# Head of a four-layer graph network on 8 cores: layers 0 and 1 rebuilt, filler matmuls added

### What is the reference?

```python
# layer 0: gated mix of neighbourhood and own projection
norm = (adj.sum(-1) + 1e-6) ** -0.5
f_hom = (adj @ ((x @ theta) * norm)) * norm
f_het = x @ W_h
gate = sigmoid(x @ W_t + b_t)
x1 = layernorm(x + elu(gate * f_hom + (1 - gate) * f_het))
# layer 1
h = (1 + eps) * x1 + adj @ x1
x2 = layernorm(x1 + relu(h @ W1 + b1) @ W2 + b2)
# layer 2: 1x1 convolution, 17-tap convolution over the nodes, messages by exp(-distance), a GRU
x3 = layernorm(x2 + gru(concat(conv_branch(x2), exp(-dist(x2)) @ relu(x2 @ w_msg.T + b_msg)), x2))
# layer 3: attention of 8 heads, masked where adj is 0, with a bias from adj
out = layernorm(x3 + attention(x3, adj) @ W_o.T)
```

### Which lines change?

The first loads are split and reordered (theta, xT, adj, adjT of graph 0, then the rest). Layer 0 has two projections, one for theta and one for W_h and W_t, each in a PSUM bank of its own; VectorE adds the bias to the gate's half only, ScalarE copies the other, GpSimd takes x - 1. In layer 1 the transposes of x1 are replaced by products with the identity times 1 + eps, summed into the aggregate's bank. Three-pass products wait for the low part only ahead of the third pass. Fillers (78 products of zeros, 256 columns each) stand in TensorE's program at six places of the head. The orders of all engines' programs are changed in many places; those of the head are shown.

```diff
+            def keep_busy(count):
+                pe.wait_ge(ready["zeros"], 1)
+                for _ in range(count):
+                    pe.matmul(lc[:, 0:N], c1_hi[:, 0:P], c1_hi[:, 0:N], start=True, stop=True)
@@ gin_aggregate
-                turn(node, lambda t: x1[:, n, t], "x1_pT")
                 pe.wait_ge(loaded["adjT"][n], 16)
                 for k in range(T):
-                    last = pe.matmul(node[:, N:2 * N], x1[:, n, k], adjT_in[:, n, k], start=k == 0, stop=k == T - 1)
+                    pe.matmul(node[:, N:2 * N], x1[:, n, k], adjT_in[:, n, k], start=k == 0, stop=False)
+                for t in range(T):
+                    last = pe.matmul(node[:, N + t * P:N + (t + 1) * P], x1[:, n, t], eye_eps[:], start=False, stop=t == T - 1)
@@ front projections
-                    pe.matmul(score[t][:, 0:3 * D], xT_in[:, g, t * P:(t + 1) * P], const("w0"), start=True, stop=True
+                    last = pe.matmul(score[0][:, t * D:(t + 1) * D], xT_in[:, g, t * P:(t + 1) * P], const("w0", 0, D), start=True, stop=True)
+                    last = pe.matmul(het_bank(g)[:, lo:lo + 2 * D], xT_in[:, g, t * P:(t + 1) * P], const("w0", D, 2 * D),
+                                     start=True, stop=True)
@@ embed; the same way in gates_conv, gates_near, keys, queries
+                pe.wait_ge(ready["x2T"], n + 1)
+                product_hi(lb[:, 0:N], "conv1", 0, x2T_hi[:, n % 2])
+                product_hi(lc[:, 0:N], "wse", 0, x2T_hi[:, n % 2])
                 pe.wait_ge(ready["x2T_lo"], n + 1)
-                product(lb[:, 0:N], "conv1", 0, (x2T_hi[:, n % 2], x2T_lo[:, n % 2])).then_inc(ready["conv1_p"], 1)
-                product(lc[:, 0:N], "wse", 0, (x2T_hi[:, n % 2], x2T_lo[:, n % 2])).then_inc(ready["se_p"], 1)
+                product_lo(lb[:, 0:N], "conv1", 0, x2T_lo[:, n % 2]).then_inc(ready["conv1_p"], 1)
+                product_lo(lc[:, 0:N], "wse", 0, x2T_lo[:, n % 2]).then_inc(ready["se_p"], 1)
@@ TensorE's order
-            front_project(0)
+            keep_busy(18)
+            project_hom(0)
+            keep_busy(22)
+            project_het(0)
             front_aggregate(0)
-            front_project(1)
+            project_het(1)
+            project_hom(1)
+            keep_busy(21)
+            front_aggregate(1)
             gin_aggregate(0)
-            front_aggregate(1)
+            keep_busy(4)
             gin_hidden(0)
-            front_project(2)
+            keep_busy(7)
             gin_out(0)
+            project_hom(2)
+            project_het(2)
             front_aggregate(2)
+            keep_busy(6)
             turn_x2(0)
@@ VectorE's order
             gin_out(0)
-            front_het(2, 1)
+            split_weights(0)
+            gate_bias_row(2)
             gin_norm(0)
-            split_weights(0)
             front_norm(1)
+            front_mix(2)
+            split_x2T(0)
@@ ScalarE: hT is a copy; VectorE's gin_sum is gone
-                act.activation(x1T[:], node[:, 0:N], ACT.Copy).then_inc(ready["x1T"], 1)
+                act.activation(hT[:], node[:, N:2 * N], ACT.Copy).then_inc(ready["hT"], 1)
-                dve.scalar_tensor_tensor(out=hT[:], in0=x1T[:], scalar=one_eps[:], in1=node[:, N:2 * N], op0=ALU.mult,
-                                         op1=ALU.add).then_inc(ready["hT"], 1)
@@ SyncE's order
+            load_consts(0, D, "w0_hom")
             load("xT", xT_in[:, 0], xT[0], 0)
-            load_consts(0, START["ident"], "w0_const")
             load_adj(0)
+            load_adjT(0)
+            load_consts(D, START["ident"], "w0_het")
             load_consts(START["ident"], LAYER_START, "front_const")
             load_x(0)
-            load_adjT(0)
             load_graph(1)
```

More of the change, by code:

```diff
@@ L117, in gnn_stack_kernel @@
         hom_in = sb("hom_in", [P, 2, T, D])
-        gate_het = sb("gate_het", [P, 2, T, 2 * D])
+        eye_eps = sb("eye_eps", [P, P])
+        gate_pre = sb("gate_pre", [P, T, D])
+        het = sb("het", [P, 2, T, D])
         gate_tanh = sb("gate_tanh", [P, 2, T, D])
@@ L195, in gnn_stack_kernel, with het_bank @@
         att = bank("att_bank")
+        def het_bank(g):
+            return (score[1], att)[g % 2]
         def score_bank(a, h):
@@ L353, in _ @@
             layer_norm(0, 0)
+            front_less1(1)
+            residual_bias(0)
             degree_norm(2)
-            residual_bias(0)
+            front_less1(2)
             layer_norm(0, 1)
@@ L359, in _ @@
             split_conv2(1)
+            degree_norm(3)
+            front_less1(3)
+            residual_bias(1)
             split_conv2(2)
-            degree_norm(3)
-            residual_bias(1)
             split_conv2(3)
@@ L414, in front_hom, with front_het @@
                 act.wait_ge(ready["norm"], g + 1)
+                act.wait_ge(ready["hom_p"], g + 1)
                 wait(act, "agg0", g - 1)
                 for t in range(T):
[L417 to L426, removed]
+                    act.activation(hom_in[:, g % 2, t], score[0][:, t * D:(t + 1) * D], ACT.Copy, scale=norm[:, g, t:t + 1]).then_inc(ready["hom_in"], 1)
             def front_gate(g):
-                act.wait_ge(ready["gate_het"], T * (g + 1))
+                act.wait_ge(ready["gate_pre"], g + 1)
                 wait(act, "gated", g - 1)
-                act.activation(gate_tanh[:, g % 2], gate_het[:, g % 2, :, D:2 * D], ACT.Tanh, scale=0.5).then_inc(ready["gate_tanh"], 1)
+                act.activation(gate_tanh[:, g % 2], gate_pre[:], ACT.Tanh, scale=0.5).then_inc(ready["gate_tanh"], 1)
+            def front_het(g):
+                act.wait_ge(ready["gate_pre"], g + 1)
+                wait(act, "mixed", g - 1)
+                by_tile = het_bank(g)[:].rearrange("p (t c) -> p t c", t=T)
+                act.activation(het[:, g % 2], by_tile[:, :, 0:D], ACT.Copy).then_inc(ready["het"], 1)
             def front_exp(g):
@@ L583, in _ @@
             front_gate(2)
+            front_het(2)
+            degree(3)
+            keep_x2T(0)
             split_conv2(0)
@@ L586, in _ @@
             split_conv2(2)
-            keep_x2T(0)
-            degree(3)
-            keep_x1T(1)
+            keep_hT(1)
+            front_exp(2)
             conv1_out(0)
+            hidden(1)
             split_conv2(3)
             squares(0)
-            hidden(1)
             round_factors(0)
-            front_exp(2)
+            messages(0)
+            front_het(3)
             nearness(0)
-            front_hom(3)
-            messages(0)
             conv_out(0)
             round_nmpT(0)
-            front_gate(3)
+            front_hom(3)
             reset_gate(0)
@@ L635, in _ @@
             keep_x2T(2)
-            seed(0, 6)
+            seed(0, 7)
+            candidate(1)
+            conv1_out(2)
             update_gate(1)
-            candidate(1)
-            seed(0, 7)
-            conv1_out(2)
+            squares(2)
             exponentials(0, 4)
-            squares(2)
-            round_factors(2)
             exponentials(0, 5)
@@ L650, in _ @@
             keep_turned(0, 6)
-            round_keys(1)
-            messages(2)
             seed(1, 0)
             round_queries(1)
+            round_factors(2)
+            round_keys(1)
             seed(1, 1)
+            conv_out(2)
+            keep_values(1)
+            keep_sums(0)
+            exponentials(1, 0)
+            seed(1, 2)
+            keep_hT(3)
             nearness(2)
[L657 to L660, removed]
             seed(1, 3)
-            keep_x1T(3)
-            keep_sums(0)
+            messages(2)
+            hidden(3)
+            exponentials(1, 1)
+            seed(1, 4)
             keep_turned(1, 0)
-            exponentials(1, 1)
-            hidden(3)
-            seed(1, 4)
             seed(1, 5)
@@ L671, in _ @@
             keep_turned(1, 1)
+            reset_gate(2)
             exponentials(1, 3)
+            keep_x2T(3)
             keep_turned(1, 2)
-            reset_gate(2)
-            keep_x2T(3)
+            candidate(2)
             keep_oT(0)
             update_gate(2)
-            candidate(2)
             conv1_out(3)
             squares(3)
+            seed(1, 6)
+            seed(1, 7)
             round_factors(3)
             exponentials(1, 4)
-            seed(1, 6)
-            seed(1, 7)
             exponentials(1, 5)
@@ L687, in _ @@
             nearness(3)
+            keep_turned(1, 5)
             keep_x3T(2)
@@ L701, in _ @@
             seed(2, 3)
+            reset_gate(3)
             exponentials(2, 0)
-            reset_gate(3)
+            candidate(3)
+            update_gate(3)
+            seed(2, 4)
+            keep_sums(1)
+            keep_values(2)
+            seed(2, 5)
             exponentials(2, 1)
[L705 to L708, removed]
             keep_turned(2, 0)
-            seed(2, 5)
+            keep_oT(1)
             exponentials(2, 2)
-            keep_values(2)
-            keep_oT(1)
```

(174 more changed lines are left out.)

162 lines of the change are left out of this document (79 added, 83 removed).

### Where does the old version spend its time?

One profiled execution on the slowest core, in us unless ns is written; L12 is line 12 of the kernel. 1 busy time (PEld: TensorE's weight loads), 2 busy tenths in 40 slices (PEclk: granted clock), 3 DMA queues, 4 the chain that ended last, 5 costly groups with the idle time before them and its releaser, 6 DMA issues.

```text
span 158.5 us, 3088 instructions; the slowest of 8 cores (153.1 to 158.5 us)
## 1 busy us (share of the span) xinstructions
PE 130.8 (83%) x1009; PEld 110.3 (70%) x1009; DVE 118.0 (74%) x393; ACT 107.2 (68%) x252; POOL 52.2 (33%) x80
## 2 busy tenths in 40 slices
PE   0654696669989999999999999999999889698730
PEld 0251585359989898887899789999878567376410
DVE  5028457979968888979886677998778995998441
ACT  3234428719155758999998899898988958299300
POOL 0052324883052201021510272112001199992202
PEclk9999559978999999999999999999999987999985
DMA  4799980000000000000000000000100000100101
GB/s 98 201 311 307 360 275 27 0 0 6 0 0 0 4 0 0 0 2 4 0 0 4 0 4 4 2 0 0 37 0 0 0 4 2 33 0 0 39 0 33
DMA packets 5664, 6.96 MB, mean 44 GB/s; under 512 B 400, under 2 KB 5264, under 8 KB 5520
## 3 DMA queue, kind: packets, MB, share of 16 engines
q1 hardware_dynamic: 5648, 6.77, 14.0%
HBM read 6.24 MB, written 0.52 MB: 43 GB/s over the span
## 4 chain that ended last, share of the span: by engine, by line
PE 62%; DVE 18%; ACT 5%; issue 5%; DMA 3%; POOL 3%; SPq 1%; POOLq 1%; DVEq 0%
PE layer_bank_b L1295 14%; PE turn_bank L1430 6%; PE score_bank L1410 5%; PE att_bank L1447 4%; DMA adj_in<-in_adj 3%; PE node_bank L1253 3%; DVE x L802 2%; PE turn_bank L1230 2%; PE node_bank L1245 2%; PE node_bank L1211 2%; DVE stats L794 2%; DVE weights L992 2%; PE node_bank L1260 2%; PE layer_bank_a L1326 2%; ACT weights L546 2%
## 5 line engine op out<-in xcount | busy, mean ns | idle before, releaser
L546 ACT ACTIVATE weights<-weights,lowest 128x256 f32<-128x256 f32 x64 | 28.5, 502 | 3.4 <-DVE lowest L992 3.4
L1430 PE MATMUL turn_bank<-consts,weights 128*128 128x128 f32 x112 | 18.0, 285 | 2.2 <-ACT weightsT L554 1.6
L291 POOL TENSOR_SCALAR var_eps<-moments 128x2 f32<-128x2 f32 x16 | 3.7, 232 | 42.3 <-DVE moments L797 42.0
L992 DVE CUSTOM_DVE_ANT_0 weights<-score_bank,mask 128x256 f32<-128x256 f32 x44 | 16.3, 417 | 1.5 <-issue 0.8
L1430 PEld LDWEIGHTS turn_bank<-consts,weights 128*128 128x128 f32 x112 | 13.3, 146 | 4.1 <-ACT weights L546 1.9
L538 ACT ACTIVATE score_bank<-adj_in,minus_we 128x512 f32<-128x512 f32 x22 | 14.7, 690 | 0.0
L554 ACT ACTIVATE weightsT<-turn_bank 128x512 f32<-128x512 f32 x20 | 11.9, 595 | 1.6 <-PE turn_bank L1430 1.3
L1220 PE MATMUL score_bank<-consts,xT_in 128*128 128x384 f32 x16 | 8.2, 651 | 5.2 <-DMA consts<-in_packed 5.2
L293 POOL TENSOR_TENSOR rstd<-var_eps,minus_half 128x2 f32<-128x2 f32 x16 | 12.0, 747 | 1.3
L323 POOL TENSOR_TENSOR edge<-edge,mask 128x512 f32<-128x512 f32 x10 | 11.9, 1195 | 0.8
L347 POOL TENSOR_TENSOR n_plus_x<-nT,x2T 128x256 f32<-128x256 f32 x4 | 3.4, 858 | 24.2 <-ACT nT L505 24.2
(11 more groups left out here) (212 smaller groups left out, 399.8 us busy)
## 6 DMA issues: line engine op xcount, KB each, us to landing
weightsT<-in_conv SPq DMA_DIRECT2D x1, 1088.0 KB, 13.6
adj_in<-in_adj SPq DMA_DIRECT2D x4, 256.0 KB, 7.7
adjT_in<-in_adjT SPq DMA_DIRECT2D x4, 256.0 KB, 8.4
consts<-in_packed SPq DMA_DIRECT2D x1, 960.0 KB, 10.7
consts<-in_packed SPq DMA_DIRECT2D x1, 576.0 KB, 8.7
xT_in<-in_xT SPq DMA_DIRECT2D x4, 128.0 KB, 7.8
x_in<-in_x SPq DMA_DIRECT2D x4, 128.0 KB, 8.4
out<-result SPq DMA_DIRECT2D x4, 128.0 KB, 1.8
```

Source lines behind the costliest of these rows:

```text
L546: act.activation(cols, cols, ACT.Exp, bias=lowest[:, h, t:t + 1], scale=-1.0).then_inc(ready["weight"], 1)
L992: dve.tensor_tensor_reduce(out=weights[:, h % GH, cols], in0=score_bank(a, h)[:, cols], in1=bias[:, cols], scale=1.0, scalar=HUGE, op0=ALU ...
L1430: last = pe.transpose(turn_bank(a, h)[:, k * N + t * P:k * N + (t + 1) * P], weights[:, h % GH, t * N + k * P:t * N + (k + 1) * P], const( ...
```

### How long did it take before?

| | us |
|---|---|
| median of 3 runs (lowest, highest) | 159.3 (158.6, 160.62) |
| the profiled execution, its time | 160.25 |
| its span on the slowest core (core 4) | 158.5 |
| TensorE busy on that core | 130.8 |
| VectorE busy | 118.0 |
| ScalarE busy | 107.2 |
| GpSimd busy | 52.2 |

### What did the forecast say?

It took TensorE, busy 78.4 of 80 us from about 40 to 120 us on the slowest core, as the bound. 159.3 - 4.5 (clock) - 2 (head) + 1 (filler delay) = 153.8, with late waits 153.5 us, range 150 to 157.5.

### What happened to the run time?

Run time went down by 3.5%.

| | before | after |
|---|---|---|
| median (lowest, highest), us | 159.16 (158.6, 160.62), 4 runs | 153.75 (153.19, 154.72), 4 runs |
| span of the slowest core in the profiled execution | 158.5 | 152.1 |
| span of the fastest core | 153.1 | 149.9 |

The ratio is 0.9653, with a 95% interval of 0.9571 to 0.9735: 5.4 us less by the medians. The profiled execution of the changed kernel took 153.95 us.

A forecast was written before the change was run, and what follows sets the result against it.

The forecast's parts named there:

- The clock and the fillers: In the head, filler matmuls keep TensorE busy so cores keep their clock: minus 4 to 5 us on the slowest core.
- 1 us of delay: In the head, 78 fillers at 0.12 us each are 9.4 us, nearly all in gaps; 1 us counted as delay.
- The condition of the term: If the cores keep their clock in the head, core 4 comes to about core 6's 153.2 us.
- The change hardly shortens the saturated work, so the end moves by as much as the head gives: From about 40 to 120 us TensorE's work stays nearly as long; only an earlier start from the head moves the end.
- The rebuilt head brings 2 us: Chain of graph 0: one copy for hT, first split ahead of the norm, embed on the high part; 2 us kept.
- The path to the other side: In the head, half of 16.4 us of low-clock fillers on the path: about 161 us; no chance of its own given.
- clock term: In the head, fillers keep the clock on the slowest core: 4.5 us less in the sum.
- head term: Shorter chain of graph 0 in the head: estimated 2 to 3 us, 2 us kept in the sum.
- late-wait term: Later waits for low parts bring a little, taking the forecast from 153.8 to 153.5 us.

### Why was the prediction right in its time and wrong in half of its sum?

It gave 153.5 us, in a range of 150 to 157.5, and the kernel took 153.75 us. The main cause of the measured 5.4 us is a pair: the filler matmuls and the late waits, by which a three-pass product waits for the low part of its operand only ahead of its last pass. Without the fillers the changed kernel took 156.46 us (0.9821 of before, against 0.9653), without the late waits 156.70 us (0.9844), and without both 159.54 us (1.0037), which is no gain. 0.0168 and 0.0191 of 159.4 us (before, as it ran beside them) are 2.7 and 3.0 us, together 5.7 us. The intervals of the single ratios are about 1% to either side, so each of the two differences is uncertain by some 2.2 us. The mean span of all cores over all executions is steadier and says the same: 150.4 us changed, 152.7 without the fillers, 153.4 without the late waits, 155.6 without both, 155.4 before.

The pair was not tried by itself in the kernel before. One at a time it gained 0.0129 by fillers and 0.0130 by late waits there. If these add up they give 0.9741, an estimate, and the 0.0088 to the measured 0.9653, 1.4 us, would come from the rebuilt layers and orders in company with the pair.

**The clock and the fillers: right in kind, somewhat too large.** The prediction said that filler matmuls keep the clock and bring 4.5 us on the slowest core, less 1 us of delay. They brought 2.7 us in the changed kernel, and 2.1 us (0.9871) when they alone were put into the kernel before; by the mean span 2.3 and 2.0 us. In the kernel before, core 4's granted clock between 15 and 25 us went from 0.66 to 1.00, from a level that mixes 1.2 and 2.4 GHz to 2.4 GHz throughout. The fillers also did what the prediction didn't have: the first projection of graph 0 took 2.93 us before, at the low clock of the start that the rows of granted clock don't show, and 1.69 us behind 18 fillers.

The condition of the term was that the cores keep their clock, so that the slowest one comes to the 153.2 us of core 6. It was not met. With fillers alone core 2 had 0.83 between 15 and 25 us, and the slowest core ended at 155.0 us. The slowest core of the changed kernel (152.1 us, the fastest 149.9) has 0.83 between 25 and 35 us, after 2.4 us in which TensorE waited ahead of the aggregate of graph 2. Nor was core 6 free of the low clock, although its 1.00 in one stretch suggests it. It had 0.89 and 0.83 in the stretches on either side:

```profile
0.00:15.00 15.00, 6.96 (x16) 3.32 (x16) 6.76 (x22) 5.44 (x17) 3.59 (x14) 0.89 0.83 238
...
25.00:35.00 10.00, 8.64 (x47) 7.03 (x46) 9.53 (x16) 6.51 (x17) 7.60 (x7) 0.83 0.02 7
```

With the fillers it ended at 151.0 us, so the whole field moved (the mean span by 2.0 us) rather than the slowest core closing up to a fixed fastest one. Core 6's own loss, taken alone, would have made the term too small; what made it too large is the slowest of eight, which still loses its clock.

What TensorE did before the clock was low does not sort the cores by itself. On core 4 it was busy 6.99 of the first 15 us in the kernel before, and 0.66 followed; with fillers 11.47 us, and 1.00 followed. But on core 2 it was busy 11.44 us with fillers, and 0.83 followed. The Trainium skill, in "TensorE: Matmul & The Clock Gate", section "What's actually happening", says that the throttled clock is the default and that activity lifts it. The start agrees, with 0.23 us for each of the first 18 fillers and 0.12 us for later ones, and so does core 4; why core 2 lost its clock stays open. Core 4 before, then cores 4 and 2 with fillers:

```profile
0.00:15.00 15.00, 6.99 (x16) 4.04 (x16) 6.32 (x21) 5.06 (x15) 2.56 (x11) 1.00 0.80 225
```

```profile
0.00:15.00 15.00, 11.47 (x63) 10.03 (x64) 6.21 (x20) 5.05 (x15) 2.53 (x11) 1.00 0.81 205
...
0.00:15.00 15.00, 11.44 (x64) 9.77 (x64) 6.76 (x22) 5.07 (x15) 3.05 (x12) 1.00 0.80 213
```

**The change hardly shortens the saturated work, so the end moves by as much as the head gives: this step failed.** The first half is nearly true of TensorE's products and says nothing of its waits. TensorE of the slowest core sat idle 1.6 of the 80 us from 40 to 120 before and 0.3 us after (0.4 to 0.9 us on the other cores). The late waits, put down as a little (0.3 us), were worth 3.0 us in the changed kernel. Alone in the old one they gave 2.1 us by the time (0.9870), of which 0.9 us are seen in the saturated work. Behind the first product of graph 0's 17-tap convolution, where that work begins, the changed kernel needs 118.6 us on its median core, with low parts waited for first 121.6 us, and the kernel before 119.8 us. Of the 3.0 us, 1.7 are idle time of TensorE; in the other 1.3 us the same products overlap less.

**The rebuilt head brings 2 us: this step failed as well.** With rebuilt layers, loads and orders alone the kernel took 159.54 us (ratio 1.0037). The head did start the convolution 1.7 us earlier on the slowest core (35.7 against 37.4 us), as was argued; but the stretch behind it took 121.4 us instead of 119.8. With the late waits in both kernels the rebuild was worth 0.8 us (0.9870 against 0.9821), and the stretch is the same (118.9 and 118.8 us): the new orders cost 1.6 us there only where products wait for the low part first. What in the new orders costs this, no run here separates.

One piece of the rebuild is worth its place. With hT made again by transposes, copy and sum, the kernel took 154.93 us, 1.5 us more (also by the mean span, 151.9 against 150.4). That time lay in the saturated work, in waits for graphs 2 and 3 (1.0 us), and not on the chain of graph 0, where the prediction had it: the convolution of graph 0 started at 33.6 us with it and at 33.7 us in the changed kernel. In "Perfetto Trace Analysis", section "Transposes", the Trainium skill advises the transpose over a standard matmul. Here the measurement goes the other way, and not for the transposes alone, as the sum came back with them: the products with the scaled identity sum into the aggregate's bank and make the sum on VectorE (0.48 us for each graph) superfluous.

**The path to the other side,** half of 16.4 us of fillers at low clock on the path, did not come about. On the slowest core 31 of 78 fillers stand on the chain, with 4.3 us (2.52, 0.48 and 1.29), and leaving all of them out still costs 2.7 us. The 161 us of this path still had the clock's 4.5 us in it, which its own condition rules out; 159.3 - 2 + 8.2 is 165.5.

So the total came out within 0.3 us of the forecast by luck: an overrated clock term and a head term that gave nothing by itself (0.8 and 2 us too much) made up for a late-wait term that was 2.7 us too small.

### What carries over to other kernels?

Where an engine's row says 98% busy, don't stop there: list its remaining waits, and ask which operand each one is for. A sum of passes that needs its last operand only in the last pass can start without it. Price such a wait by an experiment: putting it back cost 3.0 us where the trace listed 1.7 us of idle time. When TensorE has gaps in its head, look at the granted clock of all cores in all stretches before taking one core as the measure of the others, compare the duration of the same product early and late, and try products on zeros in the gaps. Before a change is credited with a gain, take its parts out one by one and together: here the largest part of the edit, the rebuilt head, gave nothing by itself.

### What did the runs show of the hardware that was not expected?

Fillers of 0.12 us each (0.21 us at the low clock) speed up a kernel although they stand in order ahead of real products: 2.1 us when alone. Their effect on the clock is not certain on a given core: with fillers in the kernel before, core 2 still had 0.83 between 15 and 25 us while core 4 had 1.00.

A granted clock of 1.00 in the rows does not always mean full speed at the start. The first projection took 2.93 us on core 4 of the kernel before, against 1.45 us for a later graph on core 6, and with fillers in that kernel the first 18 of them took 0.23 us each on core 4; the rows say 1.00 for each of these stretches.

Idle time is not the whole price of a wait: with low parts waited for first, TensorE's idle time behind the first convolution product grew by 1.7 us and the stretch by 3.0 us, though its products' durations add up the same (285.1 and 285.3 us).
